# Extra products of the identity matrix in four pauses of TensorE

## The diff under test

A helper issues `count` products of the 128 x 128 fp32 identity with itself into a PSUM region that nobody reads before it is written anew. It is called with 32 products ahead of the first turn and 6 ahead of the first value product of `prepare`; with 32 in the first attention and 12 in the second, ahead of their first masks; and with 24 ahead of the first turn of `late`. Nothing else changes.

```diff
+def keep_busy(pe, k, bank, count):
+
+    for _ in range(count):
+        pe.matmul(bank, k.ident[:], k.ident[:], start=True, stop=True, skip_group_check=True)
 ...
             pe.wait_ge(consts, 3)
+            keep_busy(pe, k, psV[1][:, 0:P], 32)
             turn(0)
             for t in range(NT):
                 if t + 1 < NT:
                     turn(t + 1)
+                if t == 0:
+                    keep_busy(pe, k, psV[1][:, 0:P], 6)
                 value(t)
 ...
             pe.matmul(psM, k.ones[0:H, :], fmd[:], start=True, stop=True).then_inc(f_all, 1)
+            if not split:
+                keep_busy(pe, k, ps[:, 7, 0:P], 32)
             if split:
                 for f in range(KT):
                     last = pe.matmul(ps[:, 7, :].rearrange("p (a n) -> p a n", a=2), k.hb[:, f, :], k.w1[:, f, :, 0:HD],
                                      start=(f == 0), stop=(f == KT - 1))
                 last.then_inc(k.mean[0], 1)
+                keep_busy(pe, k, ps[:, 0, 0:P], 12)
 ...
+            keep_busy(pe, k, k.ps[:, 7, 0:P], 24)
             for t in range(FIRST):
                 turn(t)
```

## The program it belongs to

```python
h = relu(layernorm(x)); x = x + L0(h, adj)   # attention, 16 heads of 32, then @ W_out, elu
h = relu(layernorm(x)); x = x + L1(h, adj)   # attention, 8 heads of 64, elu, then four dense layers
h = relu(layernorm(x)); x = x + L2(h, adj)   # 4-bit quantised h @ weight, relu, quantised, then adj @ it
h = relu(layernorm(x)); x = x + L3(h, adj)   # 1e-8 * normalised (adj + adj.T)/2 + I, applied to h
# one attention head:
e   = leaky_relu(src[:, None] + dst[None, :], 0.2), masked by adj
out = softmax(e, axis=-1) @ values
```

## Baseline

| what | value |
|---|---|
| median of 3 runs | 1327.21 us |
| profiled execution, its own time | 1327.73 us |
| span of its trace | 1325.7 us |
| TensorE busy in the span | 1248.8 us (94%) |
| mean granted TensorE clock | 0.982 |
| granted clock at 110 to 114, 122 to 126 us (first attention's start) | 0.63, 0.67 |
| granted clock at 690 to 695 us (second attention, second head) | 0.66 |
| granted clock at 926 to 928, 928 to 936, 936 to 942, 942 to 948 us (`late`) | 0.70, 0.50, 0.63, 1.00 |
| L309, eight products of 272 columns as 16 instructions, at 26.84 us | 3.83 us |
| L1412, four products of 512 columns as 8 instructions, at 941.99 us | 3.60 us |
| L1380, four turns of 128 columns, at 941.56 us | 0.60 us |

### Profiler output for the unedited kernel

The page is one execution under the profiler, slowest core; times in us unless marked ns, Lnnn a source line. Parts: engine busy times, 40 slices in busy tenths (PEclk is TensorE's granted clock), DMA queues, the critical chain, the costliest instruction groups (busy, mean ns, idle before and its releaser), DMA issues. The chain is left out here.

```text
span 1325.7 us, 42497 instructions
## 1 busy us (share of the span) xinstructions
PE 1248.8 (94%) x19431; PEld 981.7 (74%) x19442; DVE 943.1 (71%) x1306; ACT 850.6 (64%) x871; POOL 93.3 (7%) x89
## 2 busy tenths in 40 slices
PE   5996899999999997999789999998899999999998
PEld 4885899999999993667689999998454444444443
DVE  6767999999999978756688888877565785332011
ACT  4776999999999932555699998987575342000000
POOL 0000000000000005321000000000000012331000
PEclk9997999999999998999899999999899999999999
DMA  9854010111011002100101111100700000000111
GB/s 349 301 181 133 35 66 35 66 35 66 35 46 55 34 3 72 40 32 26 65 35 36 36 36 36 36 4 16 281 1 1 1 1 0 0 0 6 42 40 40
DMA packets 25529, 76.98 MB, mean 58 GB/s; under 512 B 2912, under 2 KB 5856, under 8 KB 20224
## 3 DMA queue, kind: packets, MB, share of 16 engines
q1 hardware_dynamic: 25360, 74.40, 15.9%
HBM read 61.61 MB, written 12.78 MB: 56 GB/s over the span
## 5 line engine op out<-in xcount | busy, mean ns | idle before, releaser
L521 ACT ACTIVATE neg<-abc,bc 128x2048 int8<-128x2048 f32 x289 | 550.5, 1986 | 3.9 <-DMA abc<-a_dram 3.0
L781 PE MATMUL att_ps<-pair,AT 128*128 128x66 f16 x4096 | 370.1, 193 | 12.8 <-DVE pair L592 8.4
L781 PEld LDWEIGHTS att_ps<-pair,AT 128*128 128x128 fp8e4 x4096 | 368.2, 98 | 13.9 <-DVE pair L592 8.5
L783 PE MATMUL att_ps<-pair,neg 128*128 128x132 f16 x4096 | 370.3, 221 | 0.0
L783 PEld LDWEIGHTS att_ps<-pair,neg 128*128 128x128 fp8e4 x4096 | 369.0, 97 | 0.0
L777 PE MATMUL att_ps<-pair,pos 128*128 128x66 f16 x4096 | 263.0, 193 | 8.6 <-DVE pair L585 3.7
L777 PEld LDWEIGHTS att_ps<-pair,pos 128*128 128x128 fp8e3 (+1 forms) x4096 | 261.4, 97 | 9.4 <-DVE pair L585 4.5
L777 PE MATMUL att_ps<-pair,neg 128*128 128x66 f16 x4096 | 262.9, 194 | 0.7 <-issue 0.7
L777 PEld LDWEIGHTS att_ps<-pair,neg 128*128 128x128 fp8e3 (+1 forms) x4096 | 261.6, 98 | 1.4 <-issue 1.4
L628 DVE TENSOR_TENSOR neg<-neg,AT 128x2048 int32<-128x2048 int32 (+1 forms) x104 | 220.3, 2119 | 7.2 <-ACT neg L521 7.0
L618 DVE TENSOR_SCALAR neg<-abc,bc 128x2048 uint8<-128x2048 f32 x95 | 120.2, 1278 | 1.9 <-DMA abc<-a_dram 1.9
(11 more groups left out here) (231 smaller groups left out, 1445.8 us busy)
## 6 DMA issues: line engine op xcount, KB each, us to landing
abc<-a_dram SPq DMA_DIRECT2D x24, 1024.0 KB, 4.6
abc<-in_adj SPq DMA_DIRECT2D x8, 1024.0 KB, 7.7
stage<-in_adj SPq DMA_DIRECT2D x8, 1024.0 KB, 7.4
X<-in_x SPq DMA_DIRECT2D x4, 1024.0 KB, 14.6
a_dram<-a SPq DMA_DIRECT2D x16, 256.0 KB, 6.0
x_dram<-x1b SPq DMA_DIRECT2D x16, 256.0 KB, 2.0
X<-x_dram SPq DMA_DIRECT2D x4, 1024.0 KB, 9.7
S<-a_dram SPq DMA_DIRECT2D x4, 1024.0 KB, 14.3
```

The lines of the kernel that those rows point to most:

```text
L521: last = act.activation(neg[:, c, :].bitcast(I8), abc[h % 2][:], ACT.Sign, bias=k.bc[:, 0, c, h:h + 1])
L781: pe.matmul(ps[:, bank, o:o + 2 * W], k.AT8[:, c, cols].bitcast(FP8), pair[b][:, c, 0].rearrange("p l w -> p (l w)"), start=first, stop=la ...
L783: last = pe.matmul(ps[:, bank, o:o + 4 * W], neg[:, c, cols].bitcast(FP8), pair[b][:, c, 1:3].rearrange("p s l w -> p (s l w)"), start=Fal ...
```

## Expected

TensorE was taken to bound most of the kernel (94% busy), waiting for VectorE and ScalarE in four pauses. The terms 0.6 + 0 - 0.3 + 2.2 gave about 2.5 us gain: 1324.8 us, range 1322.3 to 1327.4.

## On the chip

About level: a run takes 0.46% more time than it did.

The changed kernel takes 1333.42 us (median of 6 runs, 1333.01 to 1335.98), the kernel before beside it 1327.02 us (6 runs, 1326.64 to 1329.0): 1.0046 times the time before, 95% interval 1.0036 to 1.0056. It is slower by about 6 us. The profiled execution took 1335.98 us, with a span of 1334.0 us against 1325.7 us.

What follows compares the result with a forecast made beforehand.

Steps and rivals of the forecast that it cites:

- First stage, gain 0.6 us: First value product's second half: about 2 us at half clock, but ScalarE's h tile lets the next turn come only 0.6 us earlier.
- Joint stage, gain 2.2 us: Turns and first dense layer ahead at full clock, less the fillers' overrun: about 2.2 us left, kept, as no outside wait follows.
- 1.6 and 2.5 us won less 1.6 us of overrun: Joint stage: about 1.6 us won in the turns, 2.5 us in next turn and products; fillers end some 1.6 us late.
- the strongest way to a slower kernel: Clock already down at late fillers, overrun 3 us or more, clock falls again, longer attention waits: about 1329.5 us; slower chance 0.05.
- Attentions, "gain 0, perhaps a loss of 0.3 us": Both attentions: 3 and 1.3 us of half-clock time, but an earlier TensorE only waits longer at later stands; summed as -0.3 us.

## Afterwards

### Why the prediction was wrong

Forecast were 1324.8 us and a gain of 2.5 us; measured was a loss of about 6 us. The main cause: most of the loss arises ahead of the joint stage, in the first load, in the stage between the attentions and in the second attention. There the fillers give nothing back, and with them a code fetch meets a load and TensorE is at half clock for longer. Without the joint stage's fillers the changed kernel still took 1330.93 us against 1327.64 us, and in two profiles of the changed kernel the second attention ended 4.93 and 4.75 us late. The joint stage's own fillers overrun their pause, but what that costs changes from one execution to the next: from the last product of the second attention to the second dense layer one of these profiles lost 2.3 us and the other gained 0.7 us. The median was 1332.52 us with them, 1.6 us more than without, in intervals that overlap.

- **First stage, gain 0.6 us: right in kind, 0.4 us in size.** The value product's second half fell from 3.99 to 2.10 us and the next turn waited for ScalarE instead. In the second profile of the changed kernel that half took 3.24 us, since the clock fell again at 22.0 us, and the first attention still started 0.43 us earlier. A kernel without these fillers had 2.10 us and 0.36 us in one execution too, so the size is not sure. With these fillers alone the kernel was 0.22% faster (0.11 to 0.34%), of which 0.4 us are 0.03%; the rest came in later stages.

- **Joint stage, gain 2.2 us: wrong.** The step that failed here is "24 fillers take 5.2 us at full clock from about 925.2 us on, and end some 1.6 us after the turns could start". (Its own terms, 1.6 and 2.5 us won less 1.6 us of overrun, make 2.5 us and not 2.2; this changes nothing.) They took 7.22 us in the profile, since the clock was at half for part of them (0.61 granted from 930 to 934 us), and the turns started 3.6 us late. The gain on the turns, 1.8 us, did not cover that, and the clock fell again in the wait behind the turns, so the first layer kept its 6 us. In the second profile of the same kernel the turns were 3.6 us late too, but the clock stayed up, the first layer took 3.60 us, and the stage's start came out 0.7 us shorter than before. With the joint stage's fillers alone it was 1.7 us longer. So the overrun is sure, and its price hangs on where the clock falls. The prediction had named this as the strongest way to a slower kernel, at 1329.5 us and with a chance of 0.05. With 8 fillers the turns were not late and the first layer took 3.60 us; that kernel took 1329.45 us, with 24 1332.52 us.

- **Attentions, "gain 0, perhaps a loss of 0.3 us": right about the gain, wrong about what follows.** The saved half-clock time went into longer stands (3.3 us at 140 us, 2.5 us before), where the clock fell anew. In the profile this left a loss of 0.49 us at the end of the first attention; in five more profiles with the 32 fillers 0.03 us or less.

- **Missing altogether: a term for the stages that are not touched, which the sum put at nothing.** Here lies the main loss. Three places show it in the profile, with these parts of the 8.27 us:
  - First load, 1.23 us. An instruction fetch of 16 KB lay inside the 1 MB load that the first masks wait for. This was in all four profiles with the full fillers of the first stage and the first attention together, and in none with one of them. When 40 instructions more, added in the first value product, moved the fetch out of the load, the first comparison came at 116.10 us in place of 117.61 us. So the position of the code is shown as the cause of this part.
  - Stage between the attentions, 1.77 us. It has no filler and does the same work, with the clock at 0.85 in place of 0.89 over 45 us. This part is clock time: by the clock records of all eleven profiles TensorE was at half clock for 4.6 to 14.4 us of this stage, the stage took 138.8 to 143.7 us, and each us at half clock went with 0.51 us more (correlation 0.99). The kernel before had 8.5 us at half clock there, the changed kernel 11.2 and 10.9 us. The five profiles with the full fillers of both first places had 10.2 to 13.4 us, five of the six others 4.6 to 9.1 us. The sixth had the most, 14.4 us, with nothing changed ahead of this stage: so the fillers are not needed for it, and that they bring it about is likely, not shown. What goes with it is where the stage begins: its first turn came 2.4 us or more after the clock fell at the first attention's end in the six profiles with the longer stretch at half clock, and 2.2 us or less in the others.
  - Second attention, 1.83 us. Stands behind late instruction fetches grew from 1.6 to 2.5 us, and at 690 to 700 us the clock was 0.66 in place of 0.83.

  Another 1.0 us went where the clock fell at the end of the joint stage (0.91 in place of 1.00 from 1030 to 1050 us); of the three profiles nearest to this one (the same kernel again, without the joint stage's fillers, with 8 of them) none had it, while four other changed kernels did, three of them with a single place filled. It is not shown that the fillers bring it about.

The Trainium skill, "Runtime: NRT & Kernel Launch", section "Instruction fetch mechanics", says that code streams in blocks of 16 KiB through a DMA queue of the sequencer and that this is mostly hidden. The trace agrees on the blocks (148 fetches of 16,384 bytes in the span, beside 22 of 8,192 bytes). On "mostly hidden" the measurement decides: hidden in most places, but the stands behind late fetches reach 1.0 us, and one fetch lies in a load that became 1.2 us longer.

What stays open: how the 3.3 us without the late fillers divide between code and clock over many executions, and whether the fillers cause the longer time at half clock. The division above is that of profiles, one execution each, and the kernel before itself spread from 1324.3 to 1330.2 us over 21 runs. Taking the fetch out of the load removed 1.5 us at its place, but the time fell only from 1.0030 to 1.0019 with overlapping intervals, so the load is at most a part. That the broadcast load is what makes a fetch behind it late was argued from their order in time; no run took a load away, and two loads of the kernel before had no late fetch behind them.

### What to carry to other kernels

Work that only keeps the clock up should end before the pause does, and its first part has to be priced at half clock: in the joint stage 8 fillers fitted a pause of 3.5 us, 24 took 7.2 us in place of the 5.2 us forecast and did not. Before such work is added, ask whether the time that it saves reaches a wait that somebody else ends; in both attentions it did, and only the stand grew. A change of a few hundred instructions and 1 us in a kernel that streams its code has to be timed whole and against many runs, for it can move instruction fetches and clock falls in stages that it does not touch. Two profiles of one kernel are worth more than one: here the second took back the loss that the first had shown in the joint stage.

### What the runs showed of the hardware

- The clock can be at half without the record saying so: from 20 to 24 us the kernel before shows a granted clock of 1.00, but eight products take 3.99 us that take 2.10 us after the fillers. The first clock record of that trace lies at 25.67 us, so for the time ahead of it the duration is the better witness.
- Time at half clock is paid where TensorE is the limit: in the stage between the attentions each us at half clock went with 0.51 us more of the stage, over eleven executions with 4.6 to 14.4 us of it.
- One 16 KB instruction fetch inside a 1 MB broadcast load went with 1.2 us more until the load's work could start, though 16 KB are less than a fiftieth of the load. The fetch itself took 2.0 us there, and 0.9 to 1.5 us in the second attention.
- The time of one kernel on one chip spreads by 6 us over 21 executions (1324.3 to 1330.2 us), and it goes with the mean granted clock: the three shortest had 0.983, the five longest 0.977 or 0.978. In the first comparison both kernels kept within 3 us, which did not show this.
